# Squares of 32 by 32 on VectorE instead of TensorE transposes for a narrow sum, and a longer hold on the first loads

## The edit

TensorE no longer transposes `low` (`transpose_low` goes, with the threefold copy `low_x3`). VectorE transposes `low` with four instructions for each half of the tokens, each reading 32 partitions and writing `lowT_raw`, an SBUF tile of 32 partitions; ScalarE copies it twice into `lowT` (before: one copy of 96 partitions from PSUM), and VectorE subtracts for the last 32 rows from SBUF. Before `transpose_hg(1)` TensorE now waits for `low_g_ok`, since the four readers of its bank must be done. Among the loads the third slab (`lr[1]`) waits for `rest_in` instead of `first_in`, the fourth (`lr[2]`) for `lr_in[1]` instead of `rest_in`, `b0` follows it at once, and x waits for `lr_in[2]` instead of `lr_in[1]`.

```diff
--- before.py
+++ after.py
@@ -48,7 +48,7 @@
     MP = (D + NW + 63) // 64 * 64
     HALF = N // 2
     WARMUPS, SHORT_WARMUPS = 7, 2
-    assert D == 512 and N == 512 and ER == P and E == 8 and RW - CUT <= N
+    assert D == 512 and N == 512 and ER == P and E == 8 and R1 == 32 and RW - CUT <= N
 
     with ExitStack() as ctx:
         def sb(name, shape, dt=F32):
@@ -101,7 +101,7 @@
         low_half = sb("low_half", [P, TPC, LR])
         low_sum = sb("low_sum", [P, TPC, LR])
         low = sb("low", [P, TILES, R1])
-        low_x3 = sb("low_x3", [P, TILES, 3, R1])
+        lowT_raw = sb("lowT_raw", [R1, CH, N])
 
 
 
@@ -170,10 +170,9 @@
         gate_hot_ok, hot_w_ok, gates_ok, hg_ok = sem("gate_hot_ok"), sem("hot_w_ok"), sem("gates_ok"), sem("hg_ok")
         hgT_done, hgT_hi_ok, hgT_lo_ok = sem("hgT_done"), sem("hgT_hi_ok"), sem("hgT_lo_ok")
 
-        low_done, low_x_ok, low_g_ok, low_ok, low_x3_ok = (sem("low_done"), sem("low_x_ok"), sem("low_g_ok"),
-                                                           sem("low_ok"), sem("low_x3_ok"))
+        low_done, low_x_ok, low_g_ok, low_ok = sem("low_done"), sem("low_x_ok"), sem("low_g_ok"), sem("low_ok")
+        lowT_ok, lowT_hi_ok, lowT_lo_ok = sem("lowT_ok"), sem("lowT_hi_ok"), sem("lowT_lo_ok")
         low_half_ok, low_sum_ok = sem("low_half_ok"), sem("low_sum_ok")
-        lowT_done, lowT_hi_ok, lowT_lo_ok = sem("lowT_done"), sem("lowT_hi_ok"), sem("lowT_lo_ok")
         wide_done, out_ok, stored = sem("wide_done"), [sem(f"out_ok{n}") for n in range(CH * K + 1)], sem("stored")
 
         def tiles(c):
@@ -202,12 +201,12 @@
             sp.dma_start(lr_raw[:, 0, 0:NEAR + CUT], lr0r).then_inc(rest_in, 16)
 
             sp.dma_start(lr_raw[:, 1, :], lr[0]).then_inc(lr_in[1], 16)
-            sp.wait_ge(first_in, 16)
+            sp.wait_ge(rest_in, 16)
             sp.dma_start(lr_raw[:, 2, :], lr[1]).then_inc(lr_in[2], 16)
-            sp.wait_ge(rest_in, 16)
+            sp.wait_ge(lr_in[1], 16)
             sp.dma_start(lr_raw[:, 3, :], lr[2]).then_inc(lr_in[3], 16)
-            sp.wait_ge(lr_in[1], 16)
             sp.dma_start(b0_raw[:, :, :], b0).then_inc(b0_in, 16)
+            sp.wait_ge(lr_in[2], 16)
             for c in range(CH):
                 for k in range(K):
                     sp.dma_start(xy[:, k, toks(c)], x[c, k]).then_inc(x_in[c][k], 16)
@@ -292,8 +291,9 @@
                 hi(hgT_hi[:, c, :], bank[4 + c], hgT_hi_ok)
 
             def lowT_half(c):
-                act.wait_ge(lowT_done, c + 1)
-                hi(lowT[:, c, :], bank[4][0:3 * R1, :], lowT_hi_ok)
+                act.wait_ge(lowT_ok, (c + 1) * P // R1)
+                hi(lowT[0:R1, c, :], lowT_raw[:, c, :], lowT_hi_ok)
+                hi(lowT[R1:2 * R1, c, :], lowT_raw[:, c, :], lowT_hi_ok)
 
             def out_copy(n):
                 c, o, s, b = BLOCKS[n]
@@ -446,13 +446,15 @@
                 dve.tensor_tensor(low_sum[:, :, :], low_half[:, :, :], low_masked[:, s, 2, :], ALU.add).then_inc(low_sum_ok, 1)
                 dve.wait_ge(low_sum_ok, c + 1)
                 dve.tensor_reduce(low[:, s, :], low_sum[:, :, :].rearrange("p j (r l) -> p j r l", l=L), AX.X, ALU.add).then_inc(low_ok, 1)
+
                 dve.wait_ge(low_ok, c + 1)
-                dve.tensor_copy(low_x3[:, s, :, :], low[:, s, :].unsqueeze(2).to_broadcast([P, TPC, 3, R1])).then_inc(low_x3_ok, 1)
+                to = lowT_raw[:, c, :].rearrange("r (j q t) -> r j q t", j=TPC, t=R1)
+                for q in range(P // R1):
+                    dve.transpose(to[:, :, q, :], low[q * R1:(q + 1) * R1, s, :]).then_inc(lowT_ok, 1)
 
             def lowT_half(c):
-                dve.wait_ge(lowT_hi_ok, c + 1)
-                rows = slice(2 * R1, 3 * R1)
-                lo(lowT[rows, c, :], bank[4][rows, :], lowT[rows, c, :], lowT_lo_ok)
+                dve.wait_ge(lowT_hi_ok, 2 * c + 1)
+                lo(lowT[2 * R1:3 * R1, c, :], lowT_raw[:, c, :], lowT[0:R1, c, :], lowT_lo_ok)
 
             def out_copy(n):
                 c, o, s, b = BLOCKS[n]
@@ -522,12 +524,6 @@
                 for i in range(TPC):
                     mm(bank[4 + i][:, 0:2 * LR].rearrange("p (h n) -> p h n", h=2), hgT_hi[:, c, blk(i)], cd[:, :, D:RW], start=True)
                     mm(bank[4 + i][:, 0:LR], hgT_lo[:, c, blk(i)], cd[:, 0, D:RW], stop=True).then_inc(low_done, 1)
-
-            def transpose_low(c):
-                pe.wait_ge(low_x3_ok, c + 1)
-                for i, t in enumerate(tiles(c)):
-                    last = nc.tensor.transpose(bank[4][0:3 * R1, blk(i)], low_x3[:, t, :, :].rearrange("p h r -> p (h r)"), ident[:, :])
-                last.then_inc(lowT_done, 1)
 
             def wide(n):
                 c, o, s, b = BLOCKS[n]
@@ -638,13 +634,14 @@
             experts_out(1)
             wide(2)
             experts_out(2)
-            transpose_low(0)
+
+            pe.wait_ge(low_g_ok, TPC)
             transpose_hg(1)
             wide(3)
             experts_out(3)
             pe.wait_ge(b1_hi_ok, 1)
             pe.wait_ge(b1_lo_ok, 1)
-            pe.wait_ge(lowT_hi_ok, 1)
+            pe.wait_ge(lowT_hi_ok, 2)
             pe.wait_ge(lowT_lo_ok, 1)
             for n in range(K):
                 labelers_out(n)
@@ -655,11 +652,10 @@
             pe.wait_ge(out_ok[1], 1)
             wide(K + 1)
             experts_out(K + 1)
-            transpose_low(1)
             pe.wait_ge(out_ok[2], 1)
             wide(K + 2)
             experts_out(K + 2)
-            pe.wait_ge(lowT_hi_ok, 2)
+            pe.wait_ge(lowT_hi_ok, 4)
             pe.wait_ge(lowT_lo_ok, 2)
             for n in range(K, K + 3):
                 labelers_out(n)
```

## The computation

```python
def _L0_cond_ref(x, language_ids, W, Wr, A, B):        # TOP_K 2, LANG_BIAS 5.0, SCALING 2.0
    base = jnp.einsum('btd,od->bto', x, W)
    logits = jnp.einsum('btd,ed->bte', x, Wr) + bias[:, None, :]   # bias: 5.0 at language_ids
    topw, topi = jax.lax.top_k(logits, TOP_K)
    weights = jax.nn.softmax(topw, axis=-1)
    gates = jnp.sum(jax.nn.one_hot(topi, E) * weights[..., None], axis=-2)
    h = jnp.einsum('btd,erd->bter', x, A)               # E 8, R 16
    return base + SCALING * jnp.einsum('bter,bte,eor->bto', h, gates, B)

def _L1_cond_ref(x, labeler_index, W, lora_A, lora_B_w):   # 5 labelers, R 32, scaling 0.5
    base = jnp.einsum('bsi,oi->bso', x, W)
    low = jnp.einsum('bsi,bir->bsr', x, lora_A[labeler_index])
    return base + jnp.einsum('bsr,or->bso', low, lora_B_w) * LORA_SCALING

x = x + _L0_cond_ref(x, itok_B_0_7, ...)    # x: (32, 32, 512) float32, so 1024 tokens
x = x + _L1_cond_ref(x, itok_B_0_2, ...)
```

## The kernel as it stood

| | |
|---|---|
| median of 3 runs | 74.16 us (73.99 to 74.37) |
| the profiled execution's own time | 74.36 us |
| its span | 72.6 us |
| PE busy | 69.3 us (95%) x401 |
| PEld (weight loads) busy | 62.1 us (86%) x401 |
| DVE busy | 41.1 us (57%) x108 |
| ACT busy | 26.1 us (36%) x64 |
| POOL busy | 0.8 us (1%) x8 |
| chain that ended last, by engine | PE 95%; ACT 1%; issue 0% |

### One profiled run, no edit

The page is one execution under the profiler, slowest core; times in us unless marked ns, Lnnn a source line. Parts: engine busy times, 40 slices in busy tenths (PEclk is TensorE's granted clock), DMA queues, the critical chain, the costliest instruction groups (busy, mean ns, idle before and its releaser), DMA issues.

```text
span 72.6 us, 1064 instructions
## 1 busy us (share of the span) xinstructions
PE 69.3 (95%) x401; PEld 62.1 (86%) x401; DVE 41.1 (57%) x108; ACT 26.1 (36%) x64; POOL 0.8 (1%) x8
## 2 busy tenths in 40 slices
PE   5999999999999999999999999999999999999960
PEld 2389899999999999999998988888888887889940
DVE  0094489999999800199009999946159960303200
ACT  5270866995896233332253000005050000305020
POOL 4000000000000000000000000000000000000000
PEclk9999999999999999999999999999999999999999
DMA  0999999995000000000000000000009600000942
GB/s 7 315 330 311 399 311 311 360 409 160 0 0 0 0 0 0 0 9 9 0 0 0 0 0 0 0 0 0 0 0 337 236 15 0 0 0 0 353 152 72
DMA packets 3717, 7.43 MB, mean 102 GB/s; under 512 B 544, under 2 KB 800, under 8 KB 3712
## 3 DMA queue, kind: packets, MB, share of 16 engines
q1 hardware_dynamic: 3712, 7.37, 29.1%
HBM read 5.27 MB, written 2.10 MB: 101 GB/s over the span
## 4 chain that ended last, share of the span: by engine, by line
PE 95%; ACT 1%; issue 0%
PE ps L484 93%; PE ps L529 1%; PE ps L516 1%; ACT xy L301 1%
## 5 line engine op out<-in xcount | busy, mean ns | idle before, releaser
L484 PE MATMUL ps<-x_hi,mn_hi 128*128 128x512 f32 (+1 forms) x36 | 13.5, 375 | 0.0
L484 PE MATMUL ps<-x_hi,mn_lo 128*128 128x512 f32 (+1 forms) x36 | 13.2, 367 | 0.0
L484 PE MATMUL ps<-x_lo,mn_hi 128*128 128x512 f32 (+1 forms) x36 | 13.2, 366 | 0.0
L484 PE MATMUL ps<-mn_lo,x_hi 128*128 128x296 f32 x32 | 9.5, 298 | 0.0
L484 PE MATMUL ps<-mn_hi,x_lo 128*128 128x296 f32 x32 | 9.5, 298 | 0.0
L484 PE MATMUL ps<-mn_hi,x_hi 128*128 128x296 f32 x32 | 9.5, 298 | 0.0
L484 PE MATMUL ps<-r_hi,l_hi 128*128 128x288 f32 (+1 forms) x32 | 7.9, 340 | 0.0
L484 PEld LDWEIGHTS ps<-x_hi,mn_lo 128*128 128x128 f32 x36 | 6.8, 188 | 1.2
L484 PEld LDWEIGHTS ps<-x_lo,mn_hi 128*128 128x128 f32 x36 | 6.8, 189 | 1.0
L484 PEld LDWEIGHTS ps<-x_hi,mn_hi 128*128 128x128 f32 x36 | 6.8, 188 | 1.0
L484 PE MATMUL ps<-r_lo,l_hi 128*128 128x288 f32 (+1 forms) x32 | 7.6, 329 | 0.0
(11 more groups left out here) (77 smaller groups left out, 107.1 us busy)
## 6 DMA issues: line engine op xcount, KB each, us to landing
xy<-in_x SPq DMA_DIRECT2D x8, 256.0 KB, 4.9
out<-xy SPq DMA_DIRECT2D x7, 256.0 KB, 2.5
lr_raw<-in_lr SPq DMA_DIRECT2D x3, 592.0 KB, 5.8
lr_raw<-in_lr0r SPq DMA_DIRECT2D x1, 320.0 KB, 3.1
lr_raw<-in_lr0f SPq DMA_DIRECT2D x1, 272.0 KB, 2.8
aw_raw<-in_aw SPq DMA_DIRECT2D x1, 272.0 KB, 5.2
b_raw<-in_b SPq DMA_DIRECT2D x1, 256.0 KB, 3.5
out<-xy SPq DMA_DIRECT2D x2, 128.0 KB, 1.7
```

Of the source, the lines that this page charges most:

```text
L484: return nc.tensor.matmul(to, stationary, moving, start=start, stop=stop)
```

## On the chip

The edit saved 1.2% of the run time.

| | before | after |
|---|---|---|
| median of 6 runs | 74.16 us (73.99 to 74.37) | 73.10 us (73.03 to 73.79) |
| ratio, after to before | | 0.9876, 95% interval [0.9845, 0.9906] |
| the profiled execution's own time | 74.36 us | 73.79 us |
| its span | 72.6 us | 72.0 us |
| PE busy | 69.3 us x401 | 68.2 us x393 |

The kernel became 1.24% faster. A ratio leaves out executions that took over 1.5% longer than the fastest of the same kernel; in this document these are two of a later repeat of the whole change (74.36 and 74.38 us). In the rows PE is TensorE, PEld its weight loads, DVE VectorE, ACT ScalarE and SP the engine that issues the loads.

A forecast was written before the change was run, and what follows sets the result against it. The prediction took TensorE to bound the kernel, working without a real gap. From 74.16 us it took 0.88 us for removed transposes and 0.25 us for held loads, giving 73.03 us; it predicted 73.0 us, range 72.6 to 73.6.

The forecast's parts named there:

- TensorE's two groups at 0.44 us each, 0.88 us together: On TensorE, removing two groups of four transposes of `low_x3` was to save 0.44 us each, 0.88 us in all.
- The new work hides beside TensorE: Before TensorE reads `lowT`: VectorE's transposes, at 0.2 to 0.3 us each, and ScalarE's copies were to cause no wait.
- the limit worked out for it: In the labeler sums, each VectorE transpose of 32x128 could take 0.62 us before anything waits for `lowT`.
- the prediction's way to a slower kernel: At `lowT`: transposes of about 1.2 us each stall TensorE 2.3 us, giving 75.3 us; chance of slower 0.05.
- The held loads at 0.25 us: At the start: asking later for the third slab lands the second up to 1 us sooner, gaining about 0.25 us.
- later by some tenths: After the second slab: later slabs and x arrive some tenths of a us later, absorbed by splits ahead of TensorE.
- the two terms: The forecast's two savings: 0.88 us from TensorE's removed transposes and 0.25 us from the held loads at the start.

## Looking back

### Why the prediction was right on the sum and wrong on the loads

The main cause: TensorE, which bounds the kernel without a real gap from the first transposes of the expert sums to its last matmul, no longer runs its eight transposes of the labelers' sums. With VectorE's transposes alone, and the loads in their old order, the kernel took 73.11 us against 74.17 us, a ratio of 0.9863 [0.9825, 0.9901]. In the traces the distance from the first transposes of the expert sums to the last copy out of PSUM fell from 33.27 us to 32.34 us. It was 32.34 us in each of four traces without the eight transposes, whatever the loads did, and 33.26 us in the trace that kept them under the new loads.

**TensorE's two groups at 0.44 us each, 0.88 us together: right.** The traces show 0.43 us for the first group and 0.50 us for the second, 0.93 us together. The chain of waits charged 0.44 us to each; where the further 0.06 us of the second lies was not followed.

**The new work hides beside TensorE: right, and tested.** One transpose of 32x128 was put at 0.2 to 0.3 us and measured 0.300 us; the limit worked out for it was 0.62 us. Each of ScalarE's two copies of 32x512 took 0.631 us, a little over the 0.59 us taken as their bound; the 96-row copy from PSUM that they replace took 0.594 us. The miss cost nothing, since the subtraction waits for the first copy alone: it ended at 50.66 us, and the matmuls that read it began at 52.61. When VectorE did each transpose twice, 1.24 us more in each half, the last piece was ready at 51.40, still 0.49 us ahead of its reader, and the distance stayed at 32.34 us. So the prediction's way to a slower kernel, transposes of 1.2 us each, was four times off.

The Trainium skill, in "VectorE: DVE Perf Modes", section "The three transpose paths", says that VectorE transposes blocks of 32x32 on their own and never a full 128x128; the four instructions for each half here, from 32 partitions to 32 partitions, fit that, and no run tries a wider one. In its section on the TRN2 errata the same page of the Trainium skill has a float32 `tensor_tensor` of N elements at (N + 151)/0.96 ns. Carried over to a transpose of 128 elements that is 291 ns, an estimate from that page; the trace has 300 ns.

**The held loads at 0.25 us: this is the step that failed.** The prediction read a stop of 0.30 us ahead of the second slab in the one trace at hand, and took it that the slab would land up to 1 us sooner if the third were asked for later. With the holds alone changed, the kernel took 74.05 us against 74.17 us, a ratio of 0.9983 [0.9954, 1.0011], not to be told from nothing. The reason given for the gain did not hold either. ScalarE began on the second slab at 7.47 us and 6.99 us in two traces with the old order, and at 7.00, 7.22, 6.98 and 6.93 us in four with the new one. The 7.47 was one execution's value and not what the order of the loads sets. In the trace with 7.22, under the longer hold, TensorE's weight loads even stood still for 0.51 us ahead of the slab.

One half of the step does hold: TensorE follows the second slab. In four of the six traces the first transposes of the expert sums began 29.34 us after ScalarE began on that slab (36.81 after 7.47, 36.33 after 6.99, 36.32 after 6.98, 36.56 after 7.22), whichever order the loads had. So a slab that lands 0.48 us sooner is worth 0.48 us, more than the stop of 0.30 us let one read; but nothing shows that the longer hold makes it land sooner. In the other two traces something else came last: VectorE's `mn_lo` in one (30.18 us), and in the other (29.75 us) TensorE was slower by itself at the start, with weight loads of 0.33 us each up to 5.8 us where four traces have 0.19 us; why is not shown.

What the longer hold does show is a lull. From 7.2 to 9.0 us the queues moved 404 and 403 GB/s in the two traces with the old order, and 195, 97, 161 and 158 GB/s in the four with the new. A likely reason is that the fourth slab is not asked for until the second has landed, near 7 us instead of 4.4 us. The prediction had later slabs "later by some tenths", absorbed by the splits. In three of the four traces nothing was lost: ScalarE began on the largest piece of the fourth slab at 11.45 to 11.74 us, against 11.50 and 11.98 us with the old order. In one the load of the fourth slab took 5.84 us, the slab was read at 12.85 us, VectorE came through its splits late, and TensorE stood still for 0.54 us at 20.20; there the first transposes of the expert sums came 0.37 us later than before, which is why that trace shows a span only 0.6 us shorter.

**The time.** 73.0 us was forecast and 73.1 us measured, in a range of 72.6 to 73.6. The sum of 1.13 us came near the measured 1.06 us in part by luck, since 0.25 us of it was not shown to exist. The transposes were worth about what the two terms were together, 1.02 us by the ratio and 0.93 us by the traces.

**What stays open.** Whether the longer holds gain or lose a tenth or two. The median of all 12 runs of the whole change is 73.24 us, and two of them took 74.36 and 74.38 us; the kernel with the transposes alone stayed within 72.94 to 73.38 us in 6 runs. Those two executions left no trace, so that a late fourth slab made them is not shown. Nor is it shown why one load of the fourth slab took 5.84 us: two other traces with the new order asked for it just as late, at 6.97 and 6.93 us, and ScalarE read it at 10.74 and 10.71 us.

### What to carry to other kernels

Where one engine is busy from end to end, price a change by what leaves its list, and test the rest by the distance to the next reader: doubling the moved work shows in one run whether it hides. A stop that hangs on when a load lands is to be read from several traces before it enters a sum, because one trace gives one value of something that moves by half a microsecond. To separate two parts of a change, compare distances between fixed points of the bounding engine; here they agreed to 0.01 us while whole executions of the whole change ran from 73.03 to 74.38 us. And where an engine follows a load, ask what makes the load land sooner: here TensorE followed the second slab microsecond for microsecond, and the order of the loads behind it was not seen to move it.

### What the runs showed of the hardware beyond what was expected

A float32 transpose of 32x128 on VectorE takes 300 ns, and ScalarE needs 631 ns for 32x512 from SBUF where 96x512 from PSUM took 594 ns. With each load held back for one more landing the queues moved 97 to 195 GB/s from 7.2 to 9.0 us in four traces, against 403 and 404 GB/s in two without.
